# One layer of a vision tower: the stage that merges combine and attention, reordered

### What is the reference?

```python
# x (16, 3, 256, 256); cls_tok (1, 1, 256); E = 8 experts of S = 128 slots, hidden width 1024
def tok(x, scharr):
    gray = jnp.einsum('bchw,c->bhw', x, w)[:, None]
    edges = jax.lax.conv_general_dilated(gray, scharr, window_strides=(1, 1), padding='SAME', ...)
    return jnp.sqrt(jnp.square(edges)).sum(axis=1) / 2
def attn(x, WQ, WK, WV):
    q, k, v = ...                                   # three projections of 256 columns
    scores = jnp.einsum('bsk,btk->bst', q, k) * SCALE
    masked = jnp.where(jnp.tril(scores) == 0, -jnp.inf, scores)
    return jnp.einsum('bst,btv->bsv', jax.nn.softmax(masked, axis=-1), v)
def ffn(x, ...):
    xn, sn = rmsnorm(x, norm_gamma), rmsnorm(slot_embeds, slot_norm_gamma)
    logits = jnp.einsum('bnd,esd->bnes', xn, sn)
    dispatch = jax.nn.softmax(logits, axis=1)                          # over tokens
    combine = jax.nn.softmax(logits.reshape(b, n, e * s), axis=-1)     # over slots
    slots = jnp.einsum('bnd,bnes->besd', xn, dispatch)
    h = jax.nn.gelu(jnp.einsum('besd,edh->besh', slots, w1) + b1[None, :, None, :], approximate=False)
    eo = jnp.einsum('besh,ehd->besd', h, w2) + b2[None, :, None, :]
    return jnp.einsum('bmd,bnm->bnd', eo.reshape(b, e * s, DIM), combine)
h = tok(x, scharr)
h = jnp.concatenate([cls token row, h], axis=1)     # 257 tokens of 256
h = h + attn(_layernorm(h), WQ, WK, WV)
h = h + ffn(_layernorm(h), ...)
```

### Which lines change?

The merged stage gets a new order on all three engines. The normalised tokens of the next group's first two images (`attn_xhat`) are made inside the last expert, and their transposes stand ahead of the combine. Three of the four transposed combine blocks of image 0 are split before the last expert's sum. The combine of the last images moves later: image 3's two `comb_out` halves stand beside the first logits, and logits 1 and the first transposes of logits join the merged stage. Finished rows go to a tile of their own, `fin`, with two buffers, instead of `hres`. Some PSUM banks change, and the logits of the first two images are kept in the space of `cexp`. The matching order on ScalarE, the other waits, and the rest of VectorE's order are left out below.

```diff
-        pT_hi, pT_lo, prob = phase(
-            ("pT_hi", [P, R, NQ], f32r), ("pT_lo", [P, R, NQ], f32r), ("prob", [P, 2, R, NT], f32))
+        pT_hi, pT_lo, prob, fin = phase(
+            ("pT_hi", [P, R, NQ], f32r), ("pT_lo", [P, R, NQ], f32r), ("prob", [P, 2, R, NT], f32),
+            ("fin", [P, 2, R, D], f32))
...
         def xT_bank(b, comb):
-            return bank(0) if comb or b % 2 == 0 else bank(7)
+            if comb:
+                return bank(1) if b == 1 else bank(0)
+            return bank(0) if b % 2 == 0 else bank(7)
 
         def pT_bank(b, comb):
             return bank(0) if comb and b < G - 1 else bank(5)
 
         def av_bank(b, comb):
-            return bank(2) if comb and b < G - 1 else bank(6)
+            return bank(1) if comb and b < G - 1 else bank(6)
...
+        def fcls_bank(attn):
+            return ps[0:G, 512 * 4:512 * 4 + D] if attn else ps[0:G, 512 * 7:512 * 7 + D]
+
+        def logits_sb(b):
+            return cexp[:, b + 2, :, :] if b < 2 else lsb[:, b - 2, :, :]
...
                     sp.wait_ge(fin_done, g * G + b + 1)
                     sp.dma_start(out[g * G + b, 1:1 + NQ, :].rearrange("(p r) d -> p r d", r=R),
-                                 hres[:, b, :, :]).then_inc(out_stored[b], 16)
+                                 fin[:, b % 2, :, :]).then_inc(out_stored[b % 2], 16)
...
-            def attn_xT(g, b, comb):
-                n = g * G + b
+            def attn_xT(g, b, prev):
+                n, comb = g * G + b, prev is not None
                 pe.wait_ge(xhat_ready, n + 1)
-                if comb and b >= 1:
-                    pe.wait_ge(xT_split, n)
-                if comb and b == G - 1:
-                    pe.wait_ge(pT_split, g * G + 1)
+                if comb and b < 2:
+                    pe.wait_ge(cT_split, prev * G * E // 2 + b + 1)
+                if comb and b >= 2:
+                    pe.wait_ge(pT_split, n - 1)
                 if not comb and b >= 2:
                     pe.wait_ge(xT_split, n - 1)
...
             def disp_logits(g, i):
                 pe.wait_ge(yT_split, g * G + i // 2 + 1)
+                if i == 0:
+                    pe.wait_ge(h_ready, g * G + G - 1)
                 if i >= 1:
...
             def attention(g, prev):
+
                 comb = prev is not None
+                attn_xT(g, 0, prev)
+                attn_xT(g, 1, prev)
                 if comb:
                     comb_out(prev, 0, 0, True)
-                attn_xT(g, 0, comb)
+                attn_g(g, 0, comb)
                 if comb:
                     comb_out(prev, 0, 1, True)
-                else:
-                    attn_xT(g, 1, comb)
-                attn_g(g, 0)
+                attn_scores(g, 0)
                 if comb:
                     comb_cT(prev, 1, 0, True)
                     comb_cT(prev, 1, 1, True)
-                attn_v(g, 0, comb)
+                attn_v(g, 0)
                 if comb:
                     comb_cT(prev, 1, 2, True)
                     comb_cT(prev, 1, 3, True)
+                attn_g(g, 1, comb)
+                if comb:
                     comb_fin(prev, 0, True)
-                    attn_xT(g, 1, comb)
-                for b in range(G):
-                    attn_scores(g, b)
-                    if comb and b < G - 1:
-                        comb_out(prev, b + 1, 0, True)
-                    if b >= 1:
-                        attn_pT(g, b - 1, comb)
-                    if b < G - 1:
-                        attn_g(g, b + 1)
-                    if comb and b < G - 1:
-                        comb_out(prev, b + 1, 1, True)
-                    if b >= 1:
-                        attn_out(g, b - 1, comb)
-                    if comb and b < G - 2:
-                        comb_cT(prev, b + 2, 0, True)
-                        comb_cT(prev, b + 2, 1, True)
-                    if comb and b < G - 1:
-                        comb_fin(prev, b + 1, True)
-                    if b < G - 1:
-                        attn_v(g, b + 1, comb)
-                    if comb and b < G - 2:
-                        comb_cT(prev, b + 2, 2, True)
-                        comb_cT(prev, b + 2, 3, True)
-                    if b < G - 2:
-                        attn_xT(g, b + 2, comb)
-                if comb:
-                    comb_fcls(prev)
+                attn_pT(g, 0, comb)
+                if comb:
+                    comb_out(prev, 1, 0, True)
+                attn_xT(g, 2, prev)
+                attn_scores(g, 1)
+                attn_out(g, 0, comb)
+                attn_v(g, 1)
+                if comb:
+                    comb_out(prev, 1, 1, True)
+                attn_pT(g, 1, comb)
+                attn_g(g, 2, comb)
+                if comb:
+                    comb_fin(prev, 1, True)
+                    comb_cT(prev, 2, 0, True)
+                    comb_cT(prev, 2, 1, True)
+                attn_xT(g, 3, prev)
+                attn_scores(g, 2)
+                if comb:
+                    comb_cT(prev, 2, 2, True)
+                    comb_cT(prev, 2, 3, True)
+                attn_out(g, 1, comb)
+                attn_v(g, 2)
+                if comb:
+                    comb_out(prev, 2, 0, True)
+                attn_pT(g, 2, comb)
+                attn_g(g, 3, comb)
+                if comb:
+                    comb_out(prev, 2, 1, True)
+                attn_scores(g, 3)
+                if comb:
+                    comb_cT(prev, 3, 0, True)
+                    comb_cT(prev, 3, 1, True)
+                    comb_fin(prev, 2, True)
+                attn_out(g, 2, comb)
+                attn_v(g, 3)
+                if comb:
+                    comb_cT(prev, 3, 2, True)
+                    comb_cT(prev, 3, 3, True)
                 disp_yT(g, 0)
-                attn_pT(g, G - 1, comb)
+                if comb:
+                    comb_out(prev, 3, 0, True)
+                attn_pT(g, 3, comb)
                 disp_logits(g, 0)
-                attn_out(g, G - 1, comb)
+                if comb:
+                    comb_out(prev, 3, 1, True)
+                disp_logits(g, 1)
+                if comb:
+                    comb_fcls(prev, True)
+                    comb_fin(prev, 3, True)
+                disp_lT(g, 0)
+                attn_out(g, 3, comb)
+                if comb:
+                    pe.wait_ge(fcls_done, g)
 
             attention(0, None)
 
             def group(g, last):
-                disp_logits(g, 1)
-                disp_lT(g, 0)
                 disp_yT(g, 1)
...
             def comb_fin(g, b, attn):
                 n = g * G + b
                 dve.wait_ge(fin_ready, n + 1)
+                dve.wait_ge(out_stored[b % 2], 32 * g + b // 2 * 16 + 1)
+                apart(dve)
                 for r in range(R):
                     q = b * R + r
-                    m = STT(hres[:, b, r, :], fin_bank(attn)[:, r * D:(r + 1) * D], crinv[:, q:q + 1],
+                    m = STT(fin[:, b % 2, r, :], fin_bank(attn)[:, r * D:(r + 1) * D], crinv[:, q:q + 1],
                             hres[:, b, r, :], ALU.mult, ALU.add)
                 m.then_inc(fin_done, 1)
...
+            def tokens_var(g, half):
+                q = slice(half * G * R // 2, (half + 1) * G * R // 2)
+                dve.wait_ge(edge_done, g * G + half * (G // 2) + G // 2)
+                nc.vector.tensor_scalar(ve1[:, q], mv1[:, q, 1], EPS, None, ALU.add).then_inc(ve1_ready, 1)
+
+            def tokens_rstd(g, half):
+                q = slice(half * G * R // 2, (half + 1) * G * R // 2)
+                dve.wait_ge(sd1_ready, g * 2 + half + 1)
+                nc.vector.reciprocal(rstd1[:, q], sd1[:, q]).then_inc(rstd1_ready, 1)
+                dve.wait_ge(rstd1_ready, g * 2 + half + 1)
...
+            def edge_stats_last(g):
+                link = Link(token_link, TOKEN_LINKS + (g + 1) * G * T_LINKS - 3)
+                edge_stats(G - 1, link)
...
             def attention(g, prev):
+
                 comb = prev is not None
-                first_tokens(g, None)
                 link = Link(attn_link, g * A_LINKS)
+                if not comb:
+                    tokens_var(g, 0)
+                    tokens_var(g, 1)
+                    tokens_cls()
+                    tokens_rstd(g, 0)
+                    attn_xhat(g, 0, link)
+                    attn_xhat(g, 1, link)
                 attn_front(g, 0, comb)
+                if comb:
+                    expert_lo(prev, E - 1)
+                attn_front(g, 1, comb)
+                if comb:
+                    edge_stats_last(prev)
+                    tokens_var(g, 1)
+                    tokens_cls()
+                    comb_rinv(prev)
+                attn_g(g, 0)
+                tokens_rstd(g, 1)
...
+                            if j == 3 and final and odd and not last:
+                                tokens_var(g + 1, 0)
+                            if j == 5 and final and odd and not last:
```

(261 more changed lines are left out.)

31 lines of the change are left out of this document (11 added, 20 removed).

### What does the profiler show before the change?

How to read it: one execution, slowest core, us unless ns; L and a number is a source line. 1 busy time by engine, 2 the same in 40 slices (tenths; PEclk the granted TensorE clock), 3 DMA queues, 4 the chain that set the end, 5 groups by cost and what they waited for, 6 DMA issues and landing times.

```text
span 1469.2 us, 25635 instructions
## 1 busy us (share of the span) xinstructions
PE 1332.2 (91%) x8205; PEld 1173.7 (80%) x8205; DVE 1008.4 (69%) x1913; ACT 828.4 (56%) x1659; POOL 393.0 (27%) x315
## 2 busy tenths in 40 slices
PE   5877989999897789999988798999989788999998
PEld 4766768888896668888888676888889666888888
DVE  6667968777865786777766586777776587544433
ACT  3145866556443776555544487565544487655542
POOL 0002125444102014444301112444410211444420
PEclk9789999999998999999999798999999899999999
DMA  4000024343100003434200002434400001333310
GB/s 152 22 1 1 1 71 143 99 128 120 41 16 16 1 29 117 128 110 133 85 8 23 2 1 83 136 103 128 126 26 23 8 1 36 108 89 103 97 40 30
DMA packets 90401, 94.98 MB, mean 65 GB/s; under 512 B 6804, under 2 KB 82120, under 8 KB 90312
## 3 DMA queue, kind: packets, MB, share of 16 engines
q1 hardware_dynamic: 90312, 93.90, 20.8%
HBM read 86.03 MB, written 4.21 MB: 61 GB/s over the span
## 4 chain that ended last, share of the span: by engine, by line
PE 72%; DVE 15%; ACT 6%; issue 5%; SPq 1%; DMA 1%; POOL 0%; DVEq 0%; ACTq 0%; POOLq 0%
PE ps L520 23%; PE ps L522 21%; PE ps L521 21%; PE ps L525 5%; PE ps L539 2%; DVE d_lo L1328 2%; DVE tmx L1649 1%; ACT d_hi L942 1%; ACT dT L1111 1%; DVE cT_lo L1328 1%; DVE slot_lo L1680 1%; DVE dT L1665 1%; DVE yT_lo L1328 1%; DVE hres L1580 1%; DVE sm L1552 1%
## 5 line engine op out<-in xcount | busy, mean ns | idle before, releaser
L520 PE MATMUL ps<-w_hi,hT_lo 128*128 128x256 f32 x1024 | 294.3, 287 | 2.8 <-DVE hT_lo L1328 1.5
L522 PE MATMUL ps<-w_hi,hT_hi 128*128 128x256 f32 x1024 | 290.1, 283 | 0.0
L521 PE MATMUL ps<-w_lo,hT_hi 128*128 128x256 f32 x1024 | 289.7, 283 | 0.0
L475 POOL TENSOR_TENSOR w_lo<-w_in,w_hi 128x512 fp32r<-128x512 f32 x128 | 165.0, 1290 | 291.4 <-ACT w_hi L942 291.4
L1139 ACT ACTIVATE ps<-ps,b1T 128x512 f32<-128x512 f32 x256 | 167.9, 656 | 126.3 <-PE ps L522 126.2
L480 POOL TENSOR_TENSOR w_lo<-w_in,w_hi 128x512 fp32r<-128x512 f32 x128 | 165.8, 1295 | 248.8 <-DVE w_hi L1694 248.8
L1328 DVE TENSOR_TENSOR hT_lo<-ps,hT_hi 128x512 fp32r<-128x512 f32 x256 | 173.9, 687 | 84.9 <-ACT hT_hi L942 74.2
L520 PEld LDWEIGHTS ps<-w_hi,hT_lo 128*128 128x128 f32 x1024 | 195.5, 191 | 26.5 <-DVE eo_f L1701 11.4
L520 PE MATMUL ps<-slot_hi,w_lo 128*128 (+1 forms) x512 | 205.6, 402 | 1.8 <-DVE slot_lo L1680 1.7
L522 PE MATMUL ps<-slot_hi,w_hi 128*128 (+1 forms) x512 | 204.2, 399 | 0.0
L521 PE MATMUL ps<-slot_lo,w_hi 128*128 (+1 forms) x512 | 203.4, 397 | 0.0
(11 more groups left out here) (279 smaller groups left out, 2848.3 us busy)
## 6 DMA issues: line engine op xcount, KB each, us to landing
w_in<-in_L_ffn_w_dram SPq DMA_DIRECT2D x256, 256.0 KB, 2.9
xrow<-in_x_dram SPq DMA_DIRECT2D x14, 768.0 KB, 5.0
b_b<-in_L_ffn_b_dram SPq DMA_DIRECT2D x32, 128.0 KB, 3.0
out_dram<-hres SPq DMA_DIRECT2D x16, 256.0 KB, 2.0
gray<-gray SPq DMA_DIRECT2D x28, 112.0 KB, 2.4
x_p<-in_x_dram SPq DMA_DIRECT2D x2, 768.0 KB, 4.7
sn_n<-n_L_ffn_slot_embeds_dram SPq DMA_DIRECT2D x1, 1024.0 KB, 9.2
gray<-gray SPq DMA_DIRECT2D x28, 15.0 KB, 2.1
```

What stands on the lines that cost most here:

```text
L475: nc.gpsimd.tensor_tensor(w1_lo[:, q, :, :], w1_in[:, q % 2, :, :], w1_hi[:, q, :, :].bitcast(f32), ALU.subtract).then_inc(w1_split, 1)
L520: nc.tensor.matmul(o, w_lo, x_hi, start=first, stop=False, skip_group_check=shared)
L521: nc.tensor.matmul(o, w_hi, x_lo, start=False, stop=False, skip_group_check=shared)
L522: return nc.tensor.matmul(o, w_hi, x_hi, start=False, stop=last, skip_group_check=shared)
```

### How fast was the old version?

| what | value |
|---|---|
| median of 3 runs | 1467.91 us (1467.39 to 1470.8) |
| the profiled execution: its own time / its span | 1470.99 us / 1469.2 us |
| TensorE (PE) busy, of the span | 1332.2 us, 91% |
| VectorE (DVE) busy | 1008.4 us, 69% |
| ScalarE (ACT) busy | 828.4 us, 56% |
| GpSimd (POOL) busy | 393.0 us, 27% |
| chain that ended last | PE 72%, DVE 15%, ACT 6%, issue 5% |
| mean granted TensorE clock | 0.958 |

### Did it help?

The edit hardly moved the run time (+0.39%).

The changed kernel is slower. Its median is 1474.76 us (1469.49 to 1478.21, 20 runs) against 1468.47 us (1465.58 to 1474.75, 20 runs) before; the ratio is 1.0039, with a 95% interval of 1.0028 to 1.005. The forecast was 1438 us, and 1421 to 1460 us as the range.

A forecast was written before the change was run, and what follows sets the result against it. TensorE was taken as the bound, still waiting at both ends of each merged stage. Start 2.5, end 6 and clock 1.5 us made 10 us a stage, 30 us over three: 1438 us, likely 1421 to 1460 us.

The forecast's parts named there:

- in each merged stage, and there are three: In the three merged stages, refilled TensorE waits and a higher clock save 10 us each, 30 us in all.
- each image's softmax chain has less beside it: Merged stage's full middle: moved work leaves gaps; with delayed splits, 4 us lost per stage, 1480 us; slower had chance 0.11.
- 2.5 us at the start: Merged stage's start: early transposes and splits recover 2.5 of 3.6 us waited for image 0's combine weights.
- 6 of the 9.1 us of waits at the end: Merged stage's end: image 3's combine halves and image 2's later blocks fill 6 of 9.1 us of waits.
- 1.5 us of clock: Merged stage's end: busier TensorE before the logits keeps a higher clock, recovering 1.5 of 3.4 us.
- Added work is small: Staging into another tile costs the same instruction; token work inside the last expert uses VectorE beside a full TensorE.
- delay its hidden splits: Last expert: tokens and ScalarE's root delay hidden splits; part of the 4 us per stage, 1480 us case; slower 0.11.

### Why was the prediction wrong?

**The main cause.** The change slowed the kernel because its new order also runs where its filler does not exist. The first group's attention goes through the same function as the merged stages, with the combine calls left out. In the merged stages, combine work stands between an image's softmax and its use, and TensorE shows no wait for either of the two tiles named next. In the first group only two products (image 0's `v` and image 1's `qk`) are left between the scores of image 0 and the transposes of its probabilities, and TensorE waits: over the four images 7.7 us for `prob`, the probabilities, and 3.8 us for `g_lo`, which the scores read. The granted clock between 90 and 100 us was 0.57 where it had been 0.75. The first logits came 9.4 us later, and the first group's experts started 16.3 us later (220.4 us, before 204.1). With the old order put back for this group alone they started at 206.7 us and the kernel took 1459.87 us, a ratio of 0.9943 (0.9922 to 0.9963) to the kernel before. With the images' new order put into the kernel before, in this group alone, it took 1481.71 us, a ratio of 1.0098, and 8.8 of the 16.3 us appeared. The other 7.5 us came mostly behind the first logits, where the second logits were moved ahead of the fourth image's output and the wait for `yT_lo` behind both grew from 1.6 to 4.5 us; this half was read from the traces and not tried alone.

**The step that failed.** The forecast of 1438 us was 10 us "in each merged stage, and there are three", and priced only those stages; the first group's attention stood in the sum at nothing, and it cost 16.3 us. The forecast named the right danger, that "each image's softmax chain has less beside it", but placed it in the full middle of the merged stage, where the combine still covers it. The diff had the clue: each combine call is under `if comb`, and the calls between them, which are not, were reordered for both cases.

**The size of the merged gain.** The forecast's 10 us a stage were 2.5 us at the start, 6 of the 9.1 us of waits at the end, and 1.5 us of clock. Measured were 3.7, 4.5 and 2.6 us up to the next hidden products. The waits for `pT_lo` and `y` at the end, 5.8 us, did go, as forecast, and the wait for image 0's combine weights at the start shrank by 1.7 us (3.6 to 1.9 us). But 2.66 of the 9.1 us, a wait for `yT_lo`, stood behind the second logits and the fourth image's output, where the change put no filler and took some away. The second logits and the transposes that follow had covered VectorE's last residual and the token maximum; now they ran ahead of the fourth image's output, and behind it TensorE waited 7.1 us (2.2 "issue", 4.9 for `yT_lo`) where it had waited 3.6 us (0.96 and 2.66). Image 3's combine weights cost 3.1 us of a new wait besides. With the second logits moved back behind that output, and the first group's old order kept, the kernel took 1447.92 us, a ratio of 0.9869, and the merged stages were 9.0, 9.2 and 5.3 us shorter than before. So in two of the three stages this placement hid a gain near the forecast's size, though not by the sum that was forecast: the wait of 3.1 us was still there.

**The clock.** The forecast counted on 1.5 us a stage from a higher clock at the logits. The first logits did run at full speed, as TensorE's timeline shows, first before and then after:

```profile
467.36 0.63 PE L522 MATMUL ps<-snT_hi,yT_hi 128*128 128x512 f32 x1
467.79 0.63 PE L520 MATMUL ps<-snT_hi,yT_lo 128*128 128x512 f32 x1
```

```profile
476.31 0.40 PE L533 MATMUL ps<-snT_hi,yT_hi 128*128 128x512 f32 x1
476.54 0.39 PE L531 MATMUL ps<-snT_hi,yT_lo 128*128 128x512 f32 x1
```

The third logits of the changed kernel did not:

```profile
496.21 0.63 PE L533 MATMUL ps<-snT_hi,yT_hi 128*128 128x512 f32 x1
496.64 0.63 PE L531 MATMUL ps<-snT_hi,yT_lo 128*128 128x512 f32 x1
```

The starts are 0.23 us apart after busy work and 0.43 us apart after a wait: the levels of 2.4 and 1.2 GHz. The Trainium skill, "TensorE: Matmul & The Clock Gate", section "Wait — 56ns, not 53.3ns?", gives 215.7 and 426.7 ns from start to start for 512 columns. The trace agrees on the low level and shows slightly more on the high one. In the first merged stage the twelve products of the first logits took 2.9 us in place of 4.8 us. Those of the third logits took 5.3 us in place of 4.5 us, since before only about eight of the twelve had run at the low clock. Image 3's first combine half, behind its new wait of 3.1 us, took 4.3 us where the second half took 2.9 us. By these three, nothing of the 1.5 us was left in this stage.

**"Added work is small".** The forecast put the work inside the last expert at nothing, and named as a danger that it would "delay its hidden splits". It did: the experts whose group is followed by a merged stage got 1.1 to 1.9 us longer, those of the last group not at all (187.8 us both times). VectorE makes the tokens (`xhat`) ahead of a split that TensorE then waits for:

```profile
402.87 2.36 DVE L1588 TENSOR_SCALAR xhat<-edge,mv,rstd 128x256 f32<-128x256 f32 x4
406.68 0.69 DVE L1393 TENSOR_TENSOR hT_lo<-ps,hT_hi 128x512 fp32r<-128x512 f32 x1
```

```profile
407.42 0.39 PE L531 MATMUL ps<-w_hi,hT_lo 128*128 128x256 f32 x1 [1.27 <-DVE hT_lo L1393]
```

The same wait of 1.3 us stands in the last expert of each of the first three groups, and nowhere there in the kernel before; in the whole kernel the waits for `hT_lo` rose from 1.5 to 5.2 us. No run moved the tokens back alone. The last group's combine, which the forecast left out, gained 2.9 us.

### What carries over to other kernels?

Before pricing a reorder, list every call of the reordered function, and walk each with its optional work struck out: an order that hides a latency behind filler waits out that latency wherever the filler is missing. Work moved ahead of a wait is no longer there behind it, so price the next dependent chain as well as the one that is being filled. When a total barely moves, cut both timelines at shared events; here +16.3 and -10.8 us stood behind a difference of 7 us.

### What did the runs show of the hardware?

At the end of the first two merged stages, where the outer loop over groups jumps back, VectorE stood still for 2.8 us. In the changed kernel it finishes the first merged stage at 489.9 us and starts the next stage's first reduction 2.82 us later (2.75 us at the second jump), waiting for nothing that the profile shows:

```profile
489.76 0.16 DVE L1673 TENSOR_SCALAR ve<-mv 128x4 f32<-128x4 f32 x1
492.75 1.29 DVE L1714 TENSOR_REDUCE tmx<-ps 128x2 f32<-128x512 f32 x2 [2.82 <-issue]
```

After the last trip, where the program runs on into straight code, the same pair has no gap:

```profile
1181.01 0.16 DVE L1673 TENSOR_SCALAR ve<-mv 128x4 f32<-128x4 f32 x1
1181.11 1.29 DVE L1714 TENSOR_REDUCE tmx<-ps 128x2 f32<-128x512 f32 x2
```

TensorE shows the same: 2.18 and 1.89 us of "issue" at its two jumps and none at that place after the last trip, where the wait behind the fourth image's output is 4.32 us for `yT_lo` in place of 7.1 us:

```profile
1183.44 0.50 PE L531 MATMUL ps<-snT_hi,yT_lo 128*128 128x512 f32 x1 [4.32 <-DVE yT_lo L1393]
```

In the kernel with the second logits moved back VectorE's gap at the first jump is 2.56 us, beside work of TensorE. That the jump is the cause was read from these places and not tried by unrolling the loop.
